# Moving norm work between engines, fusing the second norm, and constant multiplications on TensorE in a transformer layer

## The diff under test

In the attention block: POOL instead of DVE applies the first layer norm (two operations of 128x256 a batch). The power on POOL, one operation for each tile (12 groups each), becomes three: keys of both tiles, queries of both tiles, values of both tiles. ACT instead of DVE multiplies the keys by it; DVE multiplies the queries of both tiles in one operation. The second norm, before two subtract-and-multiply operations and two of 128x512 that all stand behind the power, becomes two operations of 128x256 ahead of it and two behind it. All scatters of a step with a following batch stand between the sine products and the power, and some tiles are sent a step later. PE multiplies constants (the identity by the mask, 192 columns of float32, into columns that nothing reads) at places where it is about to wait; the expert block has 12 and 5 such multiplications with 128 columns.

```diff
@@ -126,8 +126,10 @@
 LAST = len(GROUPS) - 1
 
 SPLIT_IN = {-1: (0, 1), 0: (2, 3), 1: (4, 5), 2: (6,)}
+
+FILLS_O = {1: 4, 3: 3, 5: 8, 6: 8, 7: 2, 8: 3}
 CHOSEN = {3: 0, 5: 1, 6: 2, 7: 3, 8: 4}
-SENT = {4: (0, 1), 5: (2, 3), 6: (4, 5), 7: (6, 7, 8), 8: (9, 10, 11)}
+SENT = {4: (0, 1), 5: (2,), 6: (3, 4), 7: (5, 6, 7), 8: (8, 9, 10, 11)}
@@ -313,7 +315,7 @@
         x1 = sb("x1", [P, NT, HID])
 
         late = sb("late", [P, 4, QT, HID])
-        gated, xhat2, scaled2, h2t = (late[:, j] for j in range(4))
+        gated, _, scaled2, h2t = (late[:, j] for j in range(4))
         h2t = h2t.rearrange("p t h -> p (t h)").rearrange("p (c q) -> p c q", c=KC)
         rows = late[0:B, 0:2].rearrange("b j t h -> b (j t) h")
         rows_neg, rows_sign = late[0:B, 2], late[0:B, 3]
@@ -359,7 +361,7 @@
 
             def load_mod(b, p):
                 if not (isinstance(b, int) and b < 2):
-                    sp.wait_ge(s.h2_done, b - 1)
+                    sp.wait_ge(s.h2_done, (b - 1) * QT)
                 src = mod_rows[bass.ds(b, 1), 0:3].rearrange("o r h -> o (r h)").to_broadcast([P, 3 * HID])
                 sp.dma_start(mod[:, p].rearrange("p r h -> p (r h)"), src).then_inc(mod_in[p], 16)
@@ -414,6 +416,10 @@
             def first_rstd(b):
                 pool.wait_ge(s.var_eps, b + 1)
                 pool.tensor_tensor(rstd[:], veps[:], minus_half[:, 0:QT], ALU.pow).then_inc(s.rstd_done, 1)
+                after(pool, s.xhat_t, b)
+                pool.wait_ge(s.rstd_done, b + 1)
+                for t in range(QT):
+                    pool.tensor_scalar(xhat[:, t], x1[:, b * 2 + t], mv[:, t, 0:1], rstd[:, t:t + 1], ALU.subtract, ALU.mult).then_inc(s.xhat_done, 1)
 
             def rotate_sin(b):
@@ -429,13 +435,15 @@
 
             def group_rstd(b):
                 pool.wait_ge(s.rn_eps, b + 1)
-                for t in range(QT):
-                    part = slice(t * NG, (t + 1) * NG)
-                    pool.tensor_tensor(rn[:, part], meansq[:, part], minus_half[:, part], ALU.pow).then_inc(s.rn_done, 1)
+
+                rows = [x[:].rearrange("p (t g) -> p t g", g=NG) for x in (rn, meansq, minus_half)]
+                for groups in (slice(H, H + KV), slice(0, H), slice(H + KV, NG)):
+                    to, base, power = (x[:, :, groups] for x in rows)
+                    pool.tensor_tensor(to, base, power, ALU.pow).then_inc(s.rn_done, 1)
 
             def normed_v(b, p):
                 after(pool, s.pv_mm, 2 * b - 2)
-                pool.wait_ge(s.rn_done, (b + 1) * QT)
+                pool.wait_ge(s.rn_done, (b + 1) * 3)
                 for t in range(QT):
                     pool.tensor_tensor(
                         v[:, p, t, :, 0:D], qkv[:, p, t, (H + KV) * D:].rearrange("p (g d) -> p g d", d=D),
@@ -449,13 +457,16 @@
                 if lead:
                     rotate_sin(b + 1)
                 if b in SENT:
-                    for t in SENT[b][:-1]:
+                    for t in SENT[b] if lead else SENT[b][:2]:
                         send_rows(pool, r, rows_d, hrow, t)
                 if lead:
                     group_rstd(b + 1)
                 if lag:
                     pool.wait_ge(s.var2_eps, b)
                     pool.tensor_tensor(rstd2[:], veps2[:], minus_half[:, 0:QT], ALU.pow).then_inc(s.rstd2_done, 1)
+                if b in SENT and not lead:
+                    for t in SENT[b][2:]:
+                        send_rows(pool, r, rows_d, hrow, t)
                 if lead:
                     normed_v(b + 1, (b + 1) % 2)
                 if b + 3 < B:
@@ -464,8 +475,6 @@
                     pool.wait_ge(s.cols_mm, 1)
                     pool.wait_ge(s.rows_mm, 1)
                     pool.memset(probs[:, :, :, SC:PC], MASKED_P).then_inc(s.probs_set, 1)
-                if b in SENT:
-                    send_rows(pool, r, rows_d, hrow, SENT[b][-1])
 
             steps(step)
@@ -488,7 +497,7 @@
 
             def copy_qkv(b):
                 act.wait_ge(s.qkv_mm, b + 1)
-                after(act, s.q_done, (b - 1) * QT)
+                after(act, s.q_done, b - 1)
                 after(act, s.k_done, (b - 1) * QT * KV)
                 after(act, s.v_done, (b - 1) * QT)
                 act.activation(qkv[:, b % 2], qkv_ps[:, :, 0:QKV], ACT.Copy).then_inc(s.qkv_done, 1)
@@ -497,6 +506,15 @@
                 act.wait_ge(s.centered, b + 1)
                 after(act, s.sumsq_done, b)
                 act.activation(squares[:], qkv[:, b % 2], ACT.Square).then_inc(s.squared, 1)
+
+            def normed_k(b):
+                act.wait_ge(s.zeros_set, 1)
+                after(act, s.k_t, b)
+                act.wait_ge(s.rn_done, b * 3 + 1)
+                for t in range(QT):
+                    for c in range(KV):
+                        act.activation(kn[:, t, c], qkv[:, b % 2, t, (H + c) * D:(H + c + 1) * D].unsqueeze(1).to_broadcast([P, REP, D]),
+                                       ACT.Identity, scale=rn[:, t * NG + H + c:t * NG + H + c + 1], bias=zeros[:, 0:1]).then_inc(s.k_done, 1)
 
             def copy_qkt(b, p):
                 after(act, s.scores_mm, 2 * b - 2)
@@ -556,6 +574,8 @@
                 if here:
                     cap(b, 1)
                     exps(b, 1)
+                if lead:
+                    normed_k(b + 1)
                 if ahead:
                     copy_qkv(b + 2)
                 if lead:
@@ -601,17 +621,11 @@
                     dve.bn_stats(stats[:, t], x1[:, bass.ds(b * 2 + t, 1)]).then_inc(s.stats_done, 1)
                 dve.wait_ge(s.stats_done, 2 * b + 2)
                 gate_dve()
+                after(dve, s.xhat_done, b * QT)
                 for t in range(QT):
                     dve.bn_aggr(mv[:, t], stats[:, t]).then_inc(s.mv_done, 1)
                 dve.wait_ge(s.mv_done, 2 * b + 2)
                 dve.tensor_scalar(veps[:], mv[:, :, 1], LN_EPS, None, ALU.add).then_inc(s.var_eps, 1)
-
-            def layernorm1_apply(b):
-                after(dve, s.xhat_t, b)
-                dve.wait_ge(s.rstd_done, b + 1)
-                for t in range(QT):
-                    dve.tensor_scalar(xhat[:, t], x1[:, bass.ds(b * 2 + t, 1)].rearrange("p o h -> p (o h)"), mv[:, t, 0:1], rstd[:, t:t + 1],
-                                      ALU.subtract, ALU.mult).then_inc(s.xhat_done, 1)
 
             def rotate_cos(b):
                 dve.wait_ge(s.qkv_done, b + 1)
@@ -637,16 +651,12 @@
                 dve.wait_ge(s.sumsq_done, b + 1)
                 dve.tensor_scalar(meansq[:], sumsq[:], 1.0 / D, QK_EPS, ALU.mult, ALU.add).then_inc(s.rn_eps, 1)
 
-            def normed_qk(b):
+            def normed_q(b):
                 after(dve, s.q_t, b)
-                after(dve, s.k_t, b)
-                for t in range(QT):
-                    dve.wait_ge(s.rn_done, b * QT + t + 1)
-                    for c in range(KV):
-                        dve.tensor_scalar(kn[:, t, c], qkv[:, b % 2, t, (H + c) * D:(H + c + 1) * D].unsqueeze(1).to_broadcast([P, REP, D]),
-                                          rn[:, t * NG + H + c:t * NG + H + c + 1], None, ALU.mult).then_inc(s.k_done, 1)
-                    dve.tensor_tensor(qn[:, t].rearrange("p (g d) -> p g d", d=D), qkv[:, b % 2, t, 0:H * D].rearrange("p (g d) -> p g d", d=D),
-                                      rn[:, t * NG:t * NG + H].unsqueeze(2).to_broadcast([P, H, D]), ALU.mult).then_inc(s.q_done, 1)
+                dve.wait_ge(s.rn_done, b * 3 + 2)
+                dve.tensor_tensor(qn[:].rearrange("p t (g d) -> p t g d", d=D), qkv[:, b % 2, :, 0:H * D].rearrange("p t (g d) -> p t g d", d=D),
+                                  rn[:].rearrange("p (t g) -> p t g", g=NG)[:, :, 0:H].unsqueeze(3).to_broadcast([P, QT, H, D]),
+                                  ALU.mult).then_inc(s.q_done, 1)
 
             def normalise(b, g):
                 n = b * 2 + g
@@ -681,18 +691,19 @@
                 dve.wait_ge(s.mv2_done, 2 * b + 2)
                 dve.tensor_scalar(veps2[:], mv2[:, :, 1], LN_EPS, None, ALU.add).then_inc(s.var2_eps, 1)
 
-            def normed2(b):
-                after(dve, s.scaled2_done, b)
+            def normed2(b, p):
+                after(dve, s.h2_done, b * QT)
+                dve.wait_ge(mod_in[p], 8 * (b - p) + 16)
+                for t in range(QT):
+                    dve.scalar_tensor_tensor(out=scaled2[:, t], in0=x1[:, b * QT + t], scalar=mv2[:, t, 0:1], in1=mod[:, p, 2],
+                                             op0=ALU.subtract, op1=ALU.mult).then_inc(s.scaled2_done, 1)
+
+            def modulate(b, p):
                 dve.wait_ge(s.rstd2_done, b + 1)
                 for t in range(QT):
-                    dve.tensor_scalar(xhat2[:, t], x1[:, bass.ds(b * 2 + t, 1)].rearrange("p o h -> p (o h)"), mv2[:, t, 0:1], rstd2[:, t:t + 1],
-                                      ALU.subtract, ALU.mult).then_inc(s.xhat2_done, 1)
-
-            def modulate(b, p):
-                dve.wait_ge(s.xhat2_done, (b + 1) * QT)
```

(40 more changed lines are left out.)

## What the kernel has to compute

```python
x = L0_attn_hidden_states                               # (8, 256, 256) float32
mod = (_silu(L0_c) @ L0_wmod).reshape(8, 6, 1, -1)
sa, ca, ga, sb, cb, gb = (mod[:, j] for j in range(6))
ga, gb = ((2 * (z >= 0) - 1) * jnp.maximum(jnp.abs(z), 0.25) for z in (ga, gb))
h = _layernorm(x) * (1 + ca) + sa                       # first norm
# attention: 8 query heads, 2 key/value heads of 32, window of 64 keys
q, k, v = h @ Wq.T, h @ Wk.T, h @ Wv.T                  # split in heads
q, k = (z * cos + _rotate_half(z) * sin for z in (q, k))
q, k, v = unit(q) * 256, unit(k), unit(v)               # (z - mean) * rsqrt(var + 1e-6), per head
p = softmax(30 * tanh((q @ k.T / sqrt(32) + mask) / 30))
x = x + ga * ((p @ v) @ Wo.T)
h = _layernorm(x) * (1 + cb) + sb                       # second norm
# 16 experts and 2 shared ones, 176 wide; 4 experts a row, from the 2 best of 4 groups
s = sigmoid(h @ gate_w.T) + expert_bias                 # routing, then weights w of the 4 chosen
y = sum_e w_e * (silu(h @ w1_e) * (h @ w3_e)) @ w2_e
z = silu(h @ sw1) * (h @ sw3) @ sw2
x = x + gb * (y + z)
```

## Where the time went without the edit

| | value |
| --- | --- |
| time, median of 3 runs | 551.52 us (550.02 to 557.35) |
| time of the profiled execution | 555.66 us |
| span in the profile | 553.8 us |
| mean granted TensorE clock | 0.822 of full speed |
| PE busy | 429.3 us (78%) |
| DVE busy | 379.8 us (69%) |
| POOL busy | 265.2 us (48%) |
| ACT busy | 243.1 us (44%) |

### Its profile

One profiled execution on the slowest core, in us unless ns is written; L12 is line 12 of the kernel. 1 busy time (PEld: TensorE's weight loads), 2 busy tenths in 40 slices (PEclk: granted clock), 3 DMA queues, 4 the chain that ended last, 5 costly groups with the idle time before them and its releaser, 6 DMA issues.

```text
span 553.8 us, 10587 instructions
## 1 busy us (share of the span) xinstructions
PE 429.3 (78%) x2841; PEld 387.5 (70%) x2841; DVE 379.8 (69%) x1173; ACT 243.1 (44%) x561; POOL 265.2 (48%) x272
## 2 busy tenths in 40 slices
PE   2628887788987866762264999999999999996772
PEld 2326785767867554652254999989999999986772
DVE  1377896987977662445563887666677777753998
ACT  1447365353560502200222875666666666653210
POOL 1153460615866575072475224444444444444992
PEclk9965896877976756556557999999999999999678
DMA  8404204201130308021454044444444444447952
GB/s 311 126 5 146 87 5 138 67 28 49 54 124 22 113 32 315 9 106 51 179 218 162 15 134 123 131 125 133 130 129 140 142 143 143 147 120 254 397 204 76
DMA packets 38294, 69.68 MB, mean 126 GB/s; under 512 B 5720, under 2 KB 27864, under 8 KB 38112
## 3 DMA queue, kind: packets, MB, share of 16 engines
q1 hardware_dynamic: 31328, 49.08, 27.6%
q0 software_dynamic: 6912, 19.93, 9.7%
HBM read 42.49 MB, written 26.51 MB: 125 GB/s over the span
## 4 chain that ended last, share of the span: by engine, by line
PE 35%; DVE 8%; issue 3%; DMA 2%; another core or an unknown queue 2%; POOL 1%; ACT 0%; DVEq 0%; SPq 0%; POOLq 0%
PE up L1437 6%; PE up L1439 5%; PE up L1438 5%; PE xt_ps L1420 4%; PE y_ps L1461 3%; PE ht_ps L1446 2%; PE y_ps L1464 2%; PE y_ps L1465 2%; PE y_ps L1462 2%; PE y_ps L1463 2%; DVE yt L1317 2%; PE ht_ps L1447 2%; DMA yt<-y_d 1%; POOL y_d L1209 1%
## 5 line engine op out<-in xcount | busy, mean ns | idle before, releaser
L1209 POOL DMA_INDIRECT y_d<-yout,to x80 | 76.7, 959 | 96.4 <-ACT yout L1244 93.8
L1071 POOL DMA_INDIRECT rows_d<-hrow,slots x64 | 65.4, 1022 | 26.2 <-issue 17.4
L434 POOL TENSOR_TENSOR rn<-meansq,minus_half 128x12 f32<-128x12 f32 x16 | 36.6, 2304 | 65.1 <-DVE meansq L638 65.1
L1294 DVE SCALAR_TENSOR_TENSOR hid<-silu,xin,up 128x64 f32<-128x64 f32 (+1 forms) x160 | 47.2, 336 | 27.3 <-issue 15.8
L1223 ACT ACTIVATE f_xh<-xt_ps 128x256 fp32r<-128x256 f32 x96 | 36.9, 384 | 61.0 <-PE xt_ps L1420 35.1
L1228 ACT ACTIVATE silu<-up 128x176 f32<-128x176 f32 x112 | 35.6, 318 | 59.3 <-PE up L1439 42.8
L1437 PE MATMUL up<-w_routed,f_xh 128*128 x160 | 58.6, 366 | 0.0
L1439 PE MATMUL up<-w_routed,f_xh 128*128 x160 | 51.7, 323 | 0.0
L1438 PE MATMUL up<-w_routed,f_xl 128*128 x160 | 51.5, 322 | 0.0
L1272 DVE TENSOR_TENSOR f_xl<-xt_ps,f_xh 128x256 fp32r<-128x256 f32 x96 | 40.6, 423 | 14.4 <-ACT f_xh L1223 9.9
L1301 DVE TENSOR_TENSOR f_htl<-ht_ps,f_hth 128x256 fp32r<-128x256 f32 x112 | 46.6, 416 | 0.0
(11 more groups left out here) (259 smaller groups left out, 1323.6 us busy)
## 6 DMA issues: line engine op xcount, KB each, us to landing
xin<-rows_d SPq DMA_DIRECT2D x80, 144.0 KB
yt<-y_d SPq DMA_DIRECT2D x16, 512.0 KB, 10.7
raw<-in_w_raw SPq DMA_DIRECT2D x13, 608.0 KB, 3.9
mod<-mod_rows SPq DMA_DIRECT2D x8, 384.0 KB
w_stage<-in_w_raw SPq DMA_DIRECT2D x5, 608.0 KB, 3.8
rows_d<-zeros SPq DMA_DIRECT2D x16, 144.0 KB
x<-in_x SPq DMA_DIRECT2D x4, 512.0 KB, 8.2
x1d<-x SPq DMA_DIRECT2D x8, 256.0 KB
```

Source lines behind the costliest of these rows:

```text
L1071: pool.indirect_dma_start(rows_d, bass.IndirectOffsetOnAxis(ap=r.slots[:, t, k:k + 1], axis=0), hrow[:, t], None).then_inc(r.sent[t // QT] ...
L1209: pool.indirect_dma_start(y_d, bass.IndirectOffsetOnAxis(ap=to[:, i:i + 1], axis=0), yout[:, i % YR], None)\
L1294: dve.scalar_tensor_tensor(out=hid[:, u % HB3, to_cols], in0=silu[:, u % 2, cols], scalar=weight, in1=y, op0=ALU.mult, op1=ALU.mult).then_ ...
```

## Measured

The kernel now needs 1.2% more time.

| | before | changed |
| --- | --- | --- |
| time, median of 10 runs | 551.7 us (547.8 to 557.35) | 556.71 us (554.64 to 561.56) |
| ratio to before, 95% interval | | 1.0117 (1.0079 to 1.0155) |
| profiled execution | 555.66 us | 556.18 us |
| span in the profile | 553.8 us | 554.4 us |
| mean granted TensorE clock | 0.822 | 0.881 |

The changed kernel is slower, by 1.2% or some 5 us; it was forecast at 536 us. Ratios and intervals leave disturbed runs out, medians do not, so the two can differ by some tenths of a per cent.

What follows compares the result with a forecast made beforehand. The attention block was taken as bound by a ring of PE and DVE, with PE often at half clock, and the experts by PE at full clock. Gains 5 + 4 + 9 less 3 gave 15 us less: 536 us, range 518 to 549.

Steps and rivals of the forecast that it cites:

- The second norm: Attention block: fewer operations behind the power, some 1.3 us less per batch; PE waits 10.6 us for it; 5 us gained.
- The constant multiplications: Attention block, 165 to 265 us: lift the clock in a third of it, 9 us gained; outlasting waits, 2 us lost.
- the ring between PE and DVE: Attention block: no engine is full; PE and DVE hand each other work, PE much of it at half clock.
- the moved scatters: Attention block, step 4: two tiles scattered ahead of the power cost up to 1 us more.
- Earlier keys and DVE's relief: Attention block: keys alone after about 1 us, DVE loses some 2 us of work a batch; 4 us gained.
- The forecast's way to the other side: Clock stays half, multiplications hold up the output projection, POOL delays queries: about 558 us; chance of slower 0.09.

## Afterwards

### Why the prediction was wrong

The forecast was 536 us, 15 us less than before, in a range of 518 to 549 us. The kernel took 556.7 us against 551.7 us, 1.2% more (0.8 to 1.6%).

**The main cause: two costs of some 3 to 5 us each, against a smaller gain than forecast.** The constant multiplications, from which the forecast took a net gain of 7 us, cost about 5: the changed kernel without them had a ratio of 1.0022 to the kernel before (0.9978 to 1.0066) instead of 1.0117 (1.0079 to 1.0155). This is the largest error of the sum, some 12 of the 20 us between forecast and result. The second cost, a tile of rows that is sent late in the last attention step, was priced at nothing. The kernel before with that tile sent late, and nothing else changed, had a ratio of 1.0086 (1.0044 to 1.0129), 3.4 us more by the medians. By these ratios the rest of the change gained some 0.6%, 3.5 us; this is an estimate (0.95 + 0.86 - 1.17) and takes the costs to add up. The forecast had 9 us for it.

**The tile behind the last power, not in the sum.** The change sends two tiles of rows (8 scatters on GpSimd, 1.27 us each) behind the power of the second norm in the last attention step, where the kernel before sent one. The next block starts 4.25 us after the last of them has ended: 266.40 to 270.65 us before, 272.01 to 276.26 us changed, although the last logits came 2.3 us earlier. In four kernels that send all tiles ahead of the power, the block starts 0.5 to 0.8 us after the last tanh of the logits has started (271.39 to 271.86 us in the one without constants), so the scatters are what it waits for otherwise. The last power starts at the same time before and changed (260.65 and 260.81 us): up to there, by the traces, the constants had used up what the rest gained. Without constants it starts at 255.50 us, and the scatters behind it bring the block's start back to 270.94 us. The forecast took the ring between PE and DVE as what ends the attention block and priced the moved scatters at up to 1 us, in step 4 alone. The last step was not looked at: there GpSimd set the end of the block already. Sending all tiles ahead of the power is no free remedy: the changed kernel then took 552.5 us, 4.2 us less, but the last power started 8.8 us later (269.65 us).

**The second norm, priced at 5 us gained.** The operations behind the power shrank as said, and PE's wait for them fell from 10.6 to 2.4 us. Part of that fall is the constants', which run in the wait: without them it was 5.0 us. From the residual to the copy of the turned rows it took 9.9 us in batch 2 before and 9.5 us after (the first batch is 0), 9.6 and 9.5 us in batch 4, 12.2 and 12.0 us in batch 5; in batch 3, behind the scatters of step 4, it grew from 9.2 to 12.7 us. Only in the last batch, where PE has nothing else to do, did it shrink by more than 0.4 us, from 6.3 to 4.6 us. A wait of 10.6 us in total was counted as if it were shared out evenly; its longest piece, 6.2 us, stood in the last step, and elsewhere PE still had projection, weighing and turns ahead of it in program order. The gain that the trace shows is the 1.7 us of the last batch, and there the scatters set the block's start.

**Earlier keys and DVE's relief, priced at 4 us gained.** They may have paid: with the constants and the first norm on GpSimd taken out and all tiles ahead of the last power, the remaining change took 547.4 us, a ratio of 0.9897 to the kernel before (0.9833 to 0.9961) from six runs. No run parts this between the keys, the fused norm and the order of scatters. The later start of the power in step 4 (148.16 instead of 143.59 us) was gone a batch later: with all tiles ahead of the last power, the old order of scatters in the earlier steps gave 552.8 against 552.5 us.

**The constant multiplications, priced at 9 us gained and 2 us lost.** They raised the mean granted clock from 0.822 to 0.881, but not where the forecast wanted it: from 145 to 195 us it rose from 0.74 to 0.92, while the residual of batch 4 started 1.8 us later than before, and from 195 to 245 us, where PE is longest at half clock, only from 0.53 to 0.60 in the profiled execution. A constant was taken to last 0.5 us; it took some 0.8 us, two matmul records of 0.39 us on average, and the attention block has 98 of them in the trace, 46 us of PE's time. Some stand in the way of work that is ready. Behind the copy of the rows for the logits (late<-tp), at half clock in the changed kernel:

```profile
212.44 0.60 ACT L586 ACTIVATE late<-tp 128x512 f32<-128x512 f32 x1 [1.54 <-issue]
...
213.09 1.65 PE L794 MATMUL sc_ps<-mask_f,ident 128*128 128x192 f32 x4 [0.69 <-issue]
...
214.62 1.87 PE L971 MATMUL pv<-wgate,late 128*128 128x16 f32 x8
```

and in the kernel before:

```profile
211.52 0.60 ACT L566 ACTIVATE late<-tp 128x512 f32<-128x512 f32 x1 [1.27 <-PE tp L939]
...
212.24 1.87 PE L950 MATMUL pv<-wgate,late 128*128 128x16 f32 x8
```

The copy for the logits starts 0.9 us later (212.44 against 211.52), and the logits follow it after 2.18 instead of 0.72 us: two constants of 192 columns took 1.5 us in the way of work that was ready. That such places make up the whole cost is argued, not shown. Taken out of the changed kernel the constants brought the ratio from 1.0117 to 1.0022; taken out with all tiles ahead of the last power they gave 2.5 us back (552.5 to 550.05 us), which is not clear of noise. The forecast's way to the other side had the constants hold up the output projection, for 558 us. That came close in number, and in the constants also in cause; but it had the clock stay at half and the queries late, and not the tile in the last step, so the number is in part luck.

**The first norm on GpSimd, not in the sum.** Two tiles took it 2.44 us where DVE took 0.74, in the first batch on the path from the load of x to the first projection. The Trainium skill says of such work, in GPSIMD Engine Reference, Key points, that "the DVE is structurally ~2× faster"; here it was 3.3 times. Without constants and with all tiles ahead of the last power, the first residual started 77.25 us into the kernel with it and 73.72 us with the norm on DVE, and the whole took 550.05 and 547.43 us. The lead lasts to batch 5 at least (206.05 against 203.10 us); the difference of the two times is not clear of noise.

What stays open: how the two costs go together, and where in the attention block the constants cost their 5 us. The tile weighs 3.4 us in the kernel before and 4.2 us in the changed one, but without constants sending all tiles ahead of the power gave a ratio of 0.9990 against 1.0022, no clear difference, since the run of scatters ahead of the power has a cost of its own. The constants weigh 2.5 us with all tiles ahead and 5 us in the changed kernel, and intervals of 0.4% either way allow either size.

### What to carry to other kernels

Look for the last instruction of every engine ahead of a block's end, and for what stands between it and the next block; work that is moved "out of the way" on an idle engine may be what ends the block. A total of waits is worth little until it is known in which step its long pieces stand and whether the waiting engine is empty behind them. A higher mean clock is no gain in itself: the kernel with 0.881 was slower than the same one without constants, where the profile shows 0.838. Where such work is tried, what stands behind the wait is added to the path, at the slow clock above all; constants ahead of the wait alone were not tried here.

### What the runs showed of the hardware

The start of a block came 4.24 to 4.25 us after the end of the last indirect scatter of the block ahead in four kernels (266.40 to 270.65, 272.01 to 276.26, 270.94 to 275.19, 266.70 to 270.94 us). The Trainium skill puts the fixed part of such a DMA, mostly the receipt of its last write, at about 2 us (DMA: Bandwidth & Descriptors, Anatomy of one DMA). No run here divides the 4.25 us.

Long waits that the profile puts down to no instruction ended shortly after a run of scatters: ACT's wait for a silu of the expert block (its third before, its second changed) ended at 297.09 us before and 302.74 us changed, 2.7 us after the end of the sixteenth scatter (294.38 and 300.03 us) in both, with its input long there. In the other six kernels the same wait ended 0.4 to 2.7 us after that scatter. With four tiles in a row ahead of the last power, ACT waited 16.1 us and went on 3.3 us after the last scatter (259.16 to 262.45 us); in the other three kernels with the tiles ahead the wait without a named end in that step was on DVE (5.2 and 6.3 us) or PE (9.4 us). That such waits are late instructions is argued only. The Trainium skill says that the sequencer fetches its next page of instructions by a DMA queue of its own and calls the cost "mostly hidden" (Runtime: NRT & Kernel Launch, Instruction fetch mechanics); if that is what was seen, it was not hidden here.

A DVE operation of 128x8 took 1.87 us beside a tensor operation of GpSimd, and ended with it; the next one of the same size took 0.16 us. Kernel before:

```profile
271.96 2.22 POOL L232 TENSOR_TENSOR w_routed<-raw,w_routed 128x960 fp32r<-128x960 f32 x1 [5.56 <-ACT w_routed L1250]
...
272.35 1.87 DVE L1001 TENSOR_SCALAR l_gfar<-l_rank 128x8 f32<-128x8 f32 x1
```

271.96 + 2.22 = 274.18 and 272.35 + 1.87 = 274.22 us. The Trainium skill (SBUF — State Buffer, Who interferes with whom) has DVE in some modes and GpSimd share a port pair as an exclusive lock, held for the whole instruction. The trace agrees so far as the instruction that started second ended with the first; in which mode DVE ran it does not show.
